# Two edits in the order of work of a grouped attention block: when a turn's output weights are split, and where the value product stands on TensorE

## The chip, the core and the metric

The kernel runs on one core of a Trainium2 chip. Its time is device microseconds of one execution; the figure given for a kernel is the median of its runs. The core has five engines with a queue each: TensorE (PE), VectorE (DVE), ScalarE (ACT), GpSimd (POOL) and SyncE (SP), which here issues DMAs. Each engine executes its own instructions in the order in which they stand, and waits on semaphores that the others raise.

## The reference

Eight layers in a row on an activation of 2 x 512 tokens x 512: attention and feed-forward blocks, each behind a layer norm and added to its input. The change is in the third, an attention with 32 query heads of width 128 that share 8 key and value heads:

```python
q = (hidden_states @ Wq.T).reshape(bsz, q_len, N_HEADS, HEAD_DIM).transpose(0, 2, 1, 3)
...
q = q * cos + _rotate_half(q) * sin
...
scores = jnp.einsum('bhqd,bhkd->bhqk', q, k) * scale
scores = jnp.where(causal[None, None], scores, jnp.asarray(-1000000000.0, dt))
attn = jax.nn.softmax(scores, axis=-1)
out = jnp.einsum('bhqk,bhkd->bhqd', attn, v)
out = out.transpose(0, 2, 1, 3).reshape(bsz, q_len, N_HEADS * HEAD_DIM)
return out @ Wo.T
```

All of it is float32. Products whose result must be near float32 are made of three matmuls: each operand is held as a high part (rounded to the type fp32r by ScalarE's copy) and a low part (what is left, by a subtraction on VectorE or GpSimd). This is what "split" means here.

## The kernel before

The function is `attn0b_block`. Its first part makes keys and values of all heads and stores them in DRAM. The main loop then goes through 8 turns. A turn `i` has one key and value head and its group of 4 query heads; it goes through 8 tiles of 128 queries (4 of each of the 2 sequences), so there are 64 tiles, `at` = 0 to 63. A tile has two rounds `r` = 2at and 2at+1, of two heads each. The tile with place `qt` in its sequence sees (qt+1) x 128 keys, so most of its shapes are 128, 256, 384 or 512 columns wide.

Every engine has its own loop over `at` from -4 to 65, and its own list, written out by hand, of what it does in one pass. I call a pass "iteration at". The work is staged over iterations:

- TensorE in iteration at: `score(2at)`; `project_queries(c)` with c = at+4, one head's queries of a coming turn, 12 matmuls into the PSUM bank `aux`; `turn(2at-1)`, which transposes normalised probabilities into `turned`; `score(2at+1)`; `project_output(at-2)`, 12 matmuls into the same bank `aux`; `turn(2at)`; `times_v(at-1)`, the value product into the one PSUM bank `out`, (qt+1) matmuls of 512 columns in float32, which the trace records as two each.
- VectorE: `output_lo(at-2)`, `maximum(2at)`, `rotate(c)` (three multiplications that read `aux`), `invert(2at)`, `copy_first(2at-1)`, `maximum(2at+1)`, `add_output(at-2)`, `invert(2at+1)`, `copy_first(2at)`, `query_lo(c)`.
- ScalarE: `output_hi(at-2)`, two exponentials of round 2at, `copy_second(2at-1)`, `query_hi(c)`, two exponentials of round 2at+1, `copy_second(2at)`, and in some iterations `query_weights_hi`.
- GpSimd: key loads for the next turn in two iterations of eight, `scale(2at-1)`, `add_rotated(c)`, `scale(2at)`, and in some iterations `query_weights_lo`.
- SyncE: DMAs for values, query weights and output weights of a coming turn.

The `copy_first` and `copy_second` of a round take the transposed probabilities of its two heads out of PSUM. `times_v(at-1)` waits for all four copies of its tile (`s_copied`) and for `output_lo` of the tile before (`s_olo`), since `out` is one bank. `project_output(at-2)` waits for `output_lo(at-2)` and, as `aux` is shared, for `rotate(c)` (`s_rope`). `project_queries(c)` waits for the low part of its head's query weights (`s_wqlo`); for the four first heads of each turn but the first, `query_weights_hi` on ScalarE and `query_weights_lo` on GpSimd split these at the end of the iteration before, which is the case at the end of iterations 8i+3 to 8i+6. `project_output` of a turn's first tile, in iteration 8i+2, waits for the split of the turn's output weights (`s_wolo`), which is done once a turn in four pieces: `output_weights_hi` on ScalarE, which waits until the former turn's last output product has ended (`s_e`), and `output_weights_lo` on VectorE. SyncE reloads the buffer `wo_in` after that.

Of the kernel before, what the change touches and what calls it, by code (L numbers as in the profile page):

```python
# [27 lines left out]
TILES = BATCH * SEQ // P  # L28
# [13 lines left out]
def pair(hi, lo, *idx):  # L42
    return hi[idx], lo[idx]
# [1070 lines left out]
def attn0b_block(nc, m, d, prefix):  # L1114
# [5 lines left out]
    G, TURNS, HD, ROT = 4, 8, 128, 64  # L1120
    PAIRS = 2
    TILES_ALL = TURNS * TILES
# [11 lines left out]
    def head_of(c):  # L1134

        i, rest = divmod(c, BATCH * G)
        return (i,) + divmod(rest, G)

    def place(r):

        at, p = divmod(r, PAIRS)
        i, t = divmod(at, TILES)
        return at, i, t // QT, t % QT, p

    with ExitStack() as ctx:
# [181 lines left out]
        def _(act):  # L1327
# [53 lines left out]
            def output_weights_hi(i, j):  # L1381
                act.wait_ge(s_wo, 16 * (i + 1))
                if i >= 1:
                    act.wait_ge(s_e, TILES * i)
                act.activation(wo_hi[:, j, :], wo_in[:, j, :], ACT.Copy).then_inc(s_wohi, 1)

            def query_hi(c):
                i, b, j = head_of(c)
                act.wait_ge(s_qadd, c + 1)
                if i >= 1:  # L1390
                    act.wait_ge(s_scores, PAIRS * (TILES * (i - 1) + QT * (b + 1)))
                act.activation(qT_hi[:, j, b, :], q_cos[:, c % 2, :], ACT.Copy).then_inc(s_qhi, 1)  # L1392

            def exponential(r, e):
                at, i, b, qt, p = place(r)
                width = (qt + 1) * P
                act.wait_ge(s_max, r + 1)
                if r >= 2:
                    act.wait_ge(s_turned, 2 * (r - 2) + e + 1)
                    act.wait_ge(s_recip, r - 1)  # L1400
                act.activation(probs[:, r % 2, e, 0:width], scores[r % 2][:, e, 0:width], ACT.Exp,  # L1401
                               bias=negmax[:, r % 2, e:e + 1], accum_out=sums[:, r % 2, e:e + 1]).then_inc(s_exp, 1)

            def copy_second(r):
                at, i, b, qt, p = place(r)
                act.wait_ge(s_turned, 2 * r + 2)
                if at >= 2:
                    act.wait_ge(s_pv, at - 1)
                act.activation(probsT[:, at % 2, 0:qt + 1, 2 * p + 1, :], turned[:, 1, 0:qt + 1, :], ACT.Copy).then_inc(  # L1409
                    s_copied[1], 1)  # L1410

            def output_hi(at):
                act.wait_ge(s_pv, at + 1)
                if at >= 2:
                    act.wait_ge(s_e, at - 1)
                act.activation(oT_hi[:, at % 2, :, :], out[:, :, :], ACT.Copy).then_inc(s_ohi, 1)

            act.wait_ge(s_proj, len(kinds))
            for at in range(FIRST, LAST + 1):
                c = at + 4  # L1420
                if at >= 2:
                    output_hi(at - 2)
                if 0 <= at < TILES_ALL:
                    exponential(2 * at, 0)
                    exponential(2 * at, 1)
                if 1 <= at <= TILES_ALL:
                    copy_second(2 * at - 1)
                if c < HEADS_ALL:
                    query_hi(c)
                if at >= 0 and at % TILES == 2 and at // TILES < TURNS:  # L1430
                    for j in range(G):
                        output_weights_hi(at // TILES, j)
                if 0 <= at < TILES_ALL:
                    exponential(2 * at + 1, 0)
                    exponential(2 * at + 1, 1)
                    copy_second(2 * at)
                i, b, j = head_of(c + 1)
                if 1 <= i < TURNS and b == 0:
                    query_weights_hi(i, j)

        @block.vector
        def _(dve):
# [48 lines left out]
            def output_weights_lo(i, j):  # L1491
                dve.wait_ge(s_wohi, G * i + j + 1)
                dve.tensor_tensor(wo_lo[:, j, :], wo_in[:, j, :], wo_hi[:, j, :].bitcast(F32),
                                  ALU.subtract).then_inc(s_wolo, 1)
# [10 lines left out]
            def query_lo(c):  # L1505
                i, b, j = head_of(c)
                dve.wait_ge(s_qhi, c + 1)
                dve.tensor_tensor(qT_lo[:, j, b, :], q_cos[:, c % 2, :], qT_hi[:, j, b, :].bitcast(F32),  # L1508
                                  ALU.subtract).then_inc(s_qlo, 1)
# [25 lines left out]
            def add_output(at):  # L1535
                dve.wait_ge(s_e, at + 1)
                dve.tensor_tensor(m.x[:, at % TILES, :], m.x[:, at % TILES, :], aux[:, :], ALU.add).then_inc(s_x, 1)  # L1537

            for at in range(FIRST, LAST + 1):
                c = at + 4  # L1540
                if at >= 2:
                    output_lo(at - 2)
                if 0 <= at < TILES_ALL:
                    maximum(2 * at)
                if c < HEADS_ALL:
                    rotate(c)
                if 0 <= at < TILES_ALL:
                    invert(2 * at)
                if 1 <= at <= TILES_ALL:
                    copy_first(2 * at - 1)  # L1550
                if at >= 0 and at % TILES == 2 and at // TILES < TURNS:
                    for j in range(G):
                        output_weights_lo(at // TILES, j)
                if 0 <= at < TILES_ALL:
                    maximum(2 * at + 1)
                if at >= 2:
                    add_output(at - 2)
                if 0 <= at < TILES_ALL:
                    invert(2 * at + 1)
                    copy_first(2 * at)  # L1560
                if c < HEADS_ALL:
                    query_lo(c)

        @block.tensor
        def _(pe):
# [65 lines left out]
            def score(r):  # L1631
                at, i, b, qt, p = place(r)
                width = (qt + 1) * P
                if qt == 0 and p == 0:
                    pe.wait_ge(s_kload[b], 32 * (i + 1))
                pe.wait_ge(s_qlo, BATCH * G * i + G * b + 2 * p + 2)
                if r >= 2:
                    pe.wait_ge(s_exp, PAIRS * (r - 1))
                keys = pair(kT_hi, kT_lo, slice(None), b, slice(0, width))
                for e in range(PAIRS):  # L1640
                    queries = pair(qT_hi, qT_lo, slice(None), 2 * p + e, b, bass.ts(qt, P))
                    into = scores[r % 2][:, e, 0:width]
                    pe.matmul(into, queries[0], keys[0], start=True, stop=False)  # L1643
                    pe.matmul(into, queries[1], keys[0], start=False, stop=False)
                    pe.matmul(into, queries[0], keys[1], start=False, stop=False)
                for e in range(PAIRS):
                    last = pe.matmul(scores[r % 2][:, e, qt * P:width], m.ident16[:, :], m.mask[:, 0, :],  # L1647
                                     start=False, stop=True)
                last.then_inc(s_scores, 1)
# [11 lines left out]
            def times_v(at):  # L1661
                i, t = divmod(at, TILES)
                b, qt = divmod(t, QT)
                for copied in s_copied:
                    pe.wait_ge(copied, PAIRS * (at + 1))
                if at >= 1:
                    pe.wait_ge(s_olo, at)
                if qt == 0:
                    pe.wait_ge(s_vload[b], 16 * (i + 1))
                for k in range(qt + 1):  # L1670
                    last = pe.matmul(out[:, :, :].rearrange("v g q -> v (g q)"), v_now[:, b, k, :],  # L1671
                                     probsT[:, at % 2, k, :, :].rearrange("p g q -> p (g q)"), start=k == 0, stop=k == qt)
                last.then_inc(s_pv, 1)

            for at in range(FIRST, LAST + 1):
                c = at + 4
                if 0 <= at < TILES_ALL:
                    score(2 * at)
                if c < HEADS_ALL:
                    project_queries(c)  # L1680
                if 1 <= at <= TILES_ALL:
                    turn(2 * at - 1)
                if 0 <= at < TILES_ALL:
                    score(2 * at + 1)
                if at >= 2:
                    project_output(at - 2)
                if 0 <= at < TILES_ALL:
                    turn(2 * at)
                if 1 <= at <= TILES_ALL:
                    times_v(at - 1)  # L1690


def attn1a_block(nc, m, d, prefix):
# [1190 lines left out]
```

## Time and profile before

| What | Value |
|---|---|
| Median of 3 runs | 2813.56 us (2797.9 to 2815.13) |
| Profiled execution | 2821.09 us, of which the span of instructions is 2819.3 us |
| Mean granted TensorE clock in it | 0.874 |
| PE busy over the span | 2327.9 us (83%), 11760 matmuls |
| DVE, ACT, POOL busy | 1500.0, 1043.6, 714.7 us |
| Main loop of the block | 660 to 1480 us of the span |

The profile is of one execution. Busy time is the time in which an engine executes; a matmul's recorded end overlaps the next one's start. An idle stretch before an instruction is given with its length and with what released it. The granted clock is TensorE's as a share of its full speed; 0.50 is the lower of its two levels, 1.2 GHz, and 1.00 the upper, 2.4 GHz. Rows of the kind `PE attn0b_aux L37` name an engine, the tile written and the line of the kernel. Lines 37 to 39 are in a helper that issues the three matmuls of a split product, so there go by the tiles: `attn0b_aux<-xnT` is a query product, `attn0b_aux<-attn0b_wo_hi` an output product.

### The profile page before, as it was taken

The numbers are of one execution on the slowest core, as the hardware profiler recorded it, in microseconds if no ns is written. First come the engines' busy times: TensorE is split into PE (matmuls) and PEld (weight loads), VectorE is DVE, ScalarE is ACT, GpSimd is POOL, SyncE is SP. The second block draws the span as 40 slices with busy tenths as digits, with TensorE's granted clock in tenths as the row PEclk, the third lists the DMA queues.
The fourth block names the chain that finished last, engine by engine and source line by source line (L and its number), as shares of the span: only waits on it lengthen the run. The fifth ranks groups of instructions, "written<-read, shape, count | busy, mean of one in ns | idle before, by whom it ended". The sixth has DMA issues, their size and how long they took to land. (4 is left out here: it accounts for less than half of the span.)

```text
span 2819.3 us, 33868 instructions
## 1 busy us (share of the span) xinstructions
PE 2327.9 (83%) x11760; PEld 1595.9 (57%) x11760; DVE 1500.0 (53%) x2637; ACT 1043.6 (37%) x2521; POOL 714.7 (25%) x857
## 2 busy tenths in 40 slices
PE   4899856886988989988995579999999766899766
PEld 3333344664766766666663456666666554554355
DVE  3656545324556555555545445555555534767442
ACT  2546611222333333333331245554555312235420
POOL 0000020343433443434321011111111113634320
PEclk8657866897999999999996699999999967989967
DMA  1000010463101101111000100000000002754200
GB/s 45 1 0 1 1 41 6 133 128 85 34 30 42 35 30 43 33 44 35 16 1 22 45 11 28 28 28 28 28 28 18 1 27 79 172 79 68 53 27 30
DMA packets 101178, 111.66 MB, mean 40 GB/s; under 512 B 42082, under 2 KB 56802, under 8 KB 99859
## 3 DMA queue, kind: packets, MB, share of 16 engines
q0 software_dynamic: 58816, 42.49, 7.8%
q1 hardware_dynamic: 42194, 67.00, 7.2%
q8 instruction: 98, 1.61, 0.2%
q14 instruction: 70, 0.57, 0.1%
HBM read 82.07 MB, written 27.26 MB: 39 GB/s over the span
## 5 line engine op out<-in xcount | busy, mean ns | idle before, releaser
L1304 POOL TENSOR_TENSOR attn0b_probs<-attn0b_probs,attn0b_recip 128x128 f32<-128x128 f32 (+3 forms) x256 | 190.7, 767 | 104.4 <-DVE attn0b_recip L1521 104.2
L1890 ACT ACTIVATE attn1a_probs<-attn1a_scores,attn1a_negmax 128x128 f32<-128x128 f32 (+3 forms) x256 | 132.8, 523 | 176.0 <-DVE attn1a_negmax L2008 176.0
L975 DVE TENSOR_REDUCE attn0a_negmax<-attn0a_by_query 128x2 f32<-128x1024 f32 x128 | 151.9, 1220 | 64.4 <-PE attn0a_by_query L1054 64.3
L1401 ACT ACTIVATE attn0b_probs<-attn0b_scores,attn0b_negmax 128x128 f32<-128x128 f32 (+3 forms) x256 | 132.0, 520 | 121.2 <-DVE attn0b_negmax L1514 121.1
L37 PE MATMUL attn0b_aux<-attn0b_wo_hi,attn0b_oT_hi 128*128 128x512 f32 x256 | 113.6, 444 | 69.7 <-DVE attn0b_q_sin L1503 33.3
L1297 POOL TENSOR_TENSOR attn0b_q_cos<-attn0b_q_cos,attn0b_q_sin 128x512 f32<-128x512 f32 x64 | 82.0, 1282 | 330.3 <-DVE attn0b_q_sin L1503 330.3
L149 PE MATMUL ln_turned<-ident_f,ln_xn 128*128 128x128 f32 x256 | 67.8, 432 | 98.9 <-DVE ln_xn L121 98.9
L1671 PE MATMUL attn0b_out<-attn0b_probsT,attn0b_v_now 128*128 128x512 f32 x320 | 148.4, 594 | 0.0
L1829 POOL TENSOR_TENSOR attn1a_q_tok<-attn1a_part_a,attn1a_part_b 128x256 f32<-128x256 f32 x64 | 47.3, 739 | 349.5 <-DVE attn1a_part_b L2033 349.5
L2008 DVE TENSOR_REDUCE attn1a_negmax<-attn1a_scores 128x2 f32<-128x256 f32 (+3 forms) x128 | 105.6, 825 | 53.2 <-PE attn1a_scores L2208 50.9
L1066 PE MATMUL attn0a_by_key<-attn0a_shifted,attn0a_keys 32*128 32x512 f32 x256 | 116.8, 625 | 17.6 <-ACT probsT_odd L922 9.0
L2220 PE MATMUL attn1a_turned<-ident_f,attn1a_probs 128*128 128x128 f32 x640 | 114.2, 276 | 17.9 <-DVE attn1a_probsT L2016 16.1
L1643 PE MATMUL attn0b_scores<-attn0b_kT_hi,attn0b_qT_hi 128*128 128x128 f32 (+3 forms) x256 | 112.7, 440 | 17.8 <-DVE attn0b_qT_lo L1508 17.8
L149 PEld LDWEIGHTS ln_turned<-ident_f,ln_xn 128*128 128x128 f32 x256 | 46.9, 219 | 119.6 <-DVE ln_xn L121 119.6
L1537 DVE TENSOR_TENSOR x_resident<-x_resident,attn0b_aux 128x512 f32<-128x512 f32 x64 | 44.0, 688 | 126.2 <-PE attn0b_aux L39 126.2
L39 PE MATMUL attn0b_aux<-attn0b_wo_lo,attn0b_oT_hi 128*128 128x512 f32 x256 | 108.1, 422 | 0.0
L2220 PEld LDWEIGHTS attn1a_turned<-ident_f,attn1a_probs 128*128 128x128 f32 x640 | 75.9, 140 | 56.4 <-ACT attn1a_probs L1890 24.3
L38 PE MATMUL attn0b_aux<-attn0b_wo_hi,attn0b_oT_lo 128*128 128x512 f32 x256 | 107.4, 419 | 0.0
L1392 ACT ACTIVATE attn0b_qT_hi<-attn0b_q_cos 128x512 fp32r<-128x512 f32 x64 | 40.4, 632 | 180.3 <-POOL attn0b_q_cos L1297 180.3
L1514 DVE TENSOR_REDUCE attn0b_negmax<-attn0b_scores 128x2 f32<-128x256 f32 (+3 forms) x128 | 104.3, 815 | 4.4 <-PE attn0b_scores L1647 4.4
L1409 ACT ACTIVATE attn0b_probsT<-attn0b_turned 128x128 f32<-128x128 f32 (+3 forms) x128 | 56.1, 438 | 131.8 <-PE attn0b_turned L1658 131.6
L37 PE MATMUL attn0b_aux<-xnT,attn0b_wq_hi 128*128 128x512 f32 x240 | 101.8, 424 | 3.1 <-POOL attn0b_wq_lo L1272 3.1
(375 smaller groups left out, 6547.6 us busy)
## 6 DMA issues: line engine op xcount, KB each, us to landing
attn0b_wq_in<-in_b_q SPq DMA_DIRECT2D x8, 1024.0 KB, 5.4
attn0b_wo_in<-in_b_o SPq DMA_DIRECT2D x8, 1024.0 KB, 5.5
attn1a_wo_in<-in_b_o SPq DMA_DIRECT2D x8, 1024.0 KB, 5.2
attn1b_k_mix<-attn1b_k_spread POOLq DMA_DIRECT2D x32, 192.0 KB, 3.7
attn1b_q_mix<-attn1b_q_spread POOLq DMA_DIRECT2D x32, 192.0 KB, 4.6
attn0b_w_in<-in_b_kv SPq DMA_DIRECT2D x5, 1024.0 KB, 5.5
ffn_w<-in_ffn_w SPq DMA_DIRECT2D x4, 1024.0 KB
attn0b_vals<-attn0b_v_out SPq DMA_DIRECT2D x16, 256.0 KB, 5.7
```

The source lines that it names most:

```text
L37: pe.matmul(out, lhs[0], rhs[0], start=start, stop=False)
L38: pe.matmul(out, lhs[1], rhs[0], start=False, stop=False)
L39: return pe.matmul(out, lhs[0], rhs[1], start=False, stop=stop)
L149: last = pe.transpose(turned[t % 2][:, k, :], xn[:, t % 2, k * P:(k + 1) * P], m.ident[:, :])
L975: dve.tensor_reduce(into, by_query[g % 2][:, :, :], AX.X, ALU.max, negate=True).then_inc(s_max, 1)
L1066: pe.matmul(by_key[u % 2][:, :], keys[rows, bass.ts(b * QT + kt, P)], shifted[rows, step % 2, :], start=True, stop=True).then_inc(s_by_key, 1)
L1304: pool.tensor_tensor(x, x, recip[:, r % 2, e:e + 1].broadcast_to([P, (qt + 1) * P]), ALU.mult).then_inc(s_scaled, 1)
L1401: act.activation(probs[:, r % 2, e, 0:width], scores[r % 2][:, e, 0:width], ACT.Exp, bias=negmax[:, r % 2, e:e + 1], accum_out=sums[:, r % ...
L1643: pe.matmul(into, queries[0], keys[0], start=True, stop=False)
L1671: last = pe.matmul(out[:, :, :].rearrange("v g q -> v (g q)"), v_now[:, b, k, :], probsT[:, at % 2, k, :, :].rearrange("p g q -> p (g q)") ...
L1890: act.activation(probs[:, r % 2, e, 0:width], scores[r % 2][:, e, 0:width], ACT.Exp, bias=negmax[:, r % 2, e:e + 1], accum_out=sums[:, h % ...
L2220: last = pe.transpose(turned[:, k, :], probs[:, r % 2, e, bass.ts(k, P)], m.ident[:, :])
```

## The change

Two edits. First, `output_weights_hi` and `output_weights_lo` of turn i go from iteration 8i+2 to the end of iteration 8i+1, behind `copy_second(2at)` on ScalarE and behind `query_lo(c)` on VectorE. Second, on TensorE `times_v(at-1)` stands behind `score(2at+1)` and ahead of `project_output(at-2)`; before, it was the last of the iteration.

```diff
--- before.py
+++ after.py
@@ -1427,13 +1427,13 @@
                     copy_second(2 * at - 1)
                 if c < HEADS_ALL:
                     query_hi(c)
-                if at >= 0 and at % TILES == 2 and at // TILES < TURNS:
-                    for j in range(G):
-                        output_weights_hi(at // TILES, j)
                 if 0 <= at < TILES_ALL:
                     exponential(2 * at + 1, 0)
                     exponential(2 * at + 1, 1)
                     copy_second(2 * at)
+                if at >= 0 and at % TILES == 1 and at // TILES < TURNS:
+                    for j in range(G):
+                        output_weights_hi(at // TILES, j)
                 i, b, j = head_of(c + 1)
                 if 1 <= i < TURNS and b == 0:
                     query_weights_hi(i, j)
@@ -1548,9 +1548,6 @@
                     invert(2 * at)
                 if 1 <= at <= TILES_ALL:
                     copy_first(2 * at - 1)
-                if at >= 0 and at % TILES == 2 and at // TILES < TURNS:
-                    for j in range(G):
-                        output_weights_lo(at // TILES, j)
                 if 0 <= at < TILES_ALL:
                     maximum(2 * at + 1)
                 if at >= 2:
@@ -1560,6 +1557,9 @@
                     copy_first(2 * at)
                 if c < HEADS_ALL:
                     query_lo(c)
+                if at >= 0 and at % TILES == 1 and at // TILES < TURNS:
+                    for j in range(G):
+                        output_weights_lo(at // TILES, j)
 
         @block.tensor
         def _(pe):
@@ -1682,12 +1682,12 @@
                     turn(2 * at - 1)
                 if 0 <= at < TILES_ALL:
                     score(2 * at + 1)
+                if 1 <= at <= TILES_ALL:
+                    times_v(at - 1)
                 if at >= 2:
                     project_output(at - 2)
                 if 0 <= at < TILES_ALL:
                     turn(2 * at)
-                if 1 <= at <= TILES_ALL:
-                    times_v(at - 1)
 
 
 def attn1a_block(nc, m, d, prefix):
```

## Rows read from the trace of the kernel before

**Rows 1.** Busy time by stretch; columns: PE, PEld, DVE, ACT, POOL (instructions), granted clock, DMA.
```profile
660.00:1480.00 820.00, 736.68 (x3467) 548.98 (x3465) 455.04 (x790) 303.75 (x827) 320.25 (x374) 0.96 0.10 31
900.00:905.60 5.60, 5.47 (x14) 4.24 (x15) 2.65 (x4) 1.84 (x6) 0.00 (x0) 0.50 0.40 129
```

**Rows 2.** TensorE's waits, 660 to 1480 us: total us, times, longest.
```profile
PE attn0b_aux L37 <- DVE attn0b_q_sin L1503: 33.3, 42, 1.3
PE attn0b_aux L37 <- DVE attn0b_wo_lo L1493: 33.2, 8, 4.2
...
PE attn0b_aux L37 <- POOL attn0b_wq_lo L1272: 3.1, 7, 0.4
```

**Rows 3.** Timeline, iteration 24: start, us, engine, line [idle before <-releaser].
```profile
974.03 0.31 PE L1643 MATMUL attn0b_scores<-attn0b_kT_hi,attn0b_qT_hi 128*128 128x128 f32 x1
...
974.16 1.41 DVE L1503 TENSOR_TENSOR attn0b_q_sin<-attn0b_aux,attn0b_sin_q 64x512 f32<-64x512 f32 x2
...
974.73 0.28 PE L1647 MATMUL attn0b_scores<-mask_bf,ident_bf 128*128 128x128 bf16 x2
...
975.68 0.67 DVE L1528 COPY attn0b_probsT<-attn0b_turned 128x512 f32<-128x512 f32 x1
...
975.71 0.47 PE L37 MATMUL attn0b_aux<-attn0b_wo_hi,attn0b_oT_hi 128*128 128x512 f32 x1 [0.69 <-DVE attn0b_q_sin L1503]
```

**Rows 4.** VectorE's copies by shape, 660 to 1480 us: busy, mean ns of one.
```profile
L1528 DVE COPY attn0b_probsT<-attn0b_turned 128x384 f32<-128x384 f32 x32 | 17.2, 538 | 0.0
...
L1528 DVE COPY attn0b_probsT<-attn0b_turned 128x256 f32<-128x256 f32 x32 | 12.9, 404 | 0.0
L1528 DVE COPY attn0b_probsT<-attn0b_turned 128x128 f32<-128x128 f32 x32 | 8.7, 271 | 0.0
```

**Rows 5.** Timeline, end of iteration 21 and start of 22.
```profile
942.74 0.60 PE L1658 MATMUL attn0b_turned<-ident_f,attn0b_probs 128*128 128x128 f32 x4
...
943.18 1.02 PE L1671 MATMUL attn0b_out<-attn0b_probsT,attn0b_v_now 128*128 128x512 f32 x2
943.38 0.38 ACT L1409 ACTIVATE attn0b_probsT<-attn0b_turned 128x256 f32<-128x256 f32 x1 [0.69 <-PE attn0b_turned L1658]
...
944.36 1.41 POOL L1272 TENSOR_TENSOR attn0b_wq_lo<-attn0b_wq_in,attn0b_wq_hi 128x512 fp32r<-128x512 f32 x1 [2.10 <-ACT attn0b_wq_hi L1361]
...
945.82 0.50 PE L37 MATMUL attn0b_aux<-xnT,attn0b_wq_hi 128*128 128x512 f32 x1 [0.44 <-POOL attn0b_wq_lo L1272]
```

**Rows 6.** Timeline, TensorE, second scores of iteration 23.
```profile
961.38 0.48 PE L1643 MATMUL attn0b_scores<-attn0b_kT_hi,attn0b_qT_hi 128*128 128x512 f32 x1
...
962.84 0.29 PE L1647 MATMUL attn0b_scores<-mask_bf,ident_bf 128*128 128x128 bf16 x2
```

**Rows 7.** Timeline, iterations 18 and, from 991 us, 25 and 26.
```profile
899.08 2.71 DVE L1493 TENSOR_TENSOR attn0b_wo_lo<-attn0b_wo_in,attn0b_wo_hi 128x512 fp32r<-128x512 f32 x4 [2.04 <-ACT attn0b_wo_hi L1385]
...
900.12 0.77 PE L37 MATMUL attn0b_aux<-attn0b_wo_hi,attn0b_oT_hi 128*128 128x512 f32 x1 [4.15 <-DVE attn0b_wo_lo L1493]
...
991.87 0.38 ACT L1409 ACTIVATE attn0b_probsT<-attn0b_turned 128x256 f32<-128x256 f32 x1 [0.69 <-PE attn0b_turned L1658]
...
992.44 1.00 DVE L1508 TENSOR_TENSOR attn0b_qT_lo<-attn0b_q_cos,attn0b_qT_hi 128x512 fp32r<-128x512 f32 x1
...
994.96 0.58 ACT L1401 ACTIVATE attn0b_probs<-attn0b_scores,attn0b_negmax 128x384 f32<-128x384 f32 x1 [1.62 <-DVE attn0b_negmax L1514]
...
996.78 0.69 DVE L1501 TENSOR_TENSOR attn0b_q_cos<-attn0b_aux,attn0b_cos_q 128x512 f32<-128x512 f32 x1 [1.86 <-PE attn0b_aux L39]
```

**Rows 8.** Timeline, TensorE after gaps elsewhere: this block's first part; block attn1a.
```profile
533.53 0.62 PE L37 MATMUL attn0b_scores<-attn0b_w_hi,attn0b_cT_hi 128*128 128x512 f32 x1 [2.19 <-DVE attn0b_w_lo L1445]
...
1638.15 0.63 PE L2170 MATMUL attn1a_aux<-ident_f,attn1a_q_tok 128*128 128x128 f32 x4 [1.81 <-POOL attn1a_q_tok L1829]
```

**Rows 9.** Timeline, iteration 60.
```profile
1435.40 0.48 PE L37 MATMUL attn0b_aux<-attn0b_wo_hi,attn0b_oT_hi 128*128 128x512 f32 x1
...
1435.87 0.69 DVE L1528 COPY attn0b_probsT<-attn0b_turned 128x512 f32<-128x512 f32 x1
```

## The prediction

> **What bounds the kernel now.** The change touches one of eight blocks, so I first asked for the busy time in its main loop, 820 us for 64 tiles [rows 1]. TensorE is busy for 736.68 us of them, VectorE for 455, ScalarE for 304, GpSimd for 320. The time of a tile is TensorE's work plus the waits between its groups of matmuls. Then I read those waits [rows 2]: 33.3 us in 42 places until VectorE has rotated the queries, 33.2 us in 8 places (4.15 each) until VectorE has made the low half of the output weights, 3.1 us in 7 places until GpSimd has made a low half of the query weights. An edit is worth what it takes from or adds to these waits. Last I read the timeline around one wait of each kind and asked, in the order of the code, what the instruction that now comes first would wait for. I call `at` the iteration, `c` = at+4 its head, and number the iterations in a turn 8i to 8i+7.
>
> **Part 1, the value product in front of the output product.** It adds no instruction. times_v(at-1) needs both copies of the last turned tile, copy_first(2at-1) on VectorE and copy_second(2at-1) on ScalarE. On VectorE that copy stands behind rotate(c) and invert(2at). Iteration 24 shows it [rows 3]: TensorE is through with its scores at 975.01 (974.73+0.28); the rotation ends at 975.57 (974.16+1.41); the output product, which waits for the rotation, starts 0.14 later at 975.71; the copy ends at 976.35 (975.68+0.67). Today the copy's time is covered by the output product. With the value product first, TensorE would start at 976.35+0.14 = 976.49, so 0.78 us later, and the output product afterwards finds the rotation long done. The wait for the rotation isn't hidden, it is replaced by a wait for the rotation and the copy behind it. The copy starts 0.11 after the rotation's end, so each iteration loses 0.11 plus the copy: 0.78 for 512 columns; with 0.27, 0.40 and 0.54 for 128, 256 and 384 [rows 4] it is 0.38, 0.51 and 0.65. Iterations with both a rotation and a value product: 14 of 8i and 8i+4 (512 columns), 14 of 8i+1 and 8i+5 (128), 7 of 8i+6 (256), 15 of 8i+3 and 8i+7 (384); iteration 1 is left out, and 8i+2 comes below. 14 x 0.78 + 14 x 0.38 + 7 x 0.51 + 15 x 0.65 = 10.9 + 5.3 + 3.6 + 9.8 = **29.6 us more**. The copies on ScalarE end earlier (they wait only for turn(2at-1)) and don't count.
>
> **Part 2, what the value product covered where it stood.** It was the last of an iteration, between turn(2at) and the next scores. In iterations 8i+3 to 8i+6 of seven turns, a chain starts at the end of turn(2at): copy_second(2at), query_weights_hi on ScalarE, query_weights_lo on GpSimd, and project_queries(c+1) needs it. At the end of iteration 21 [rows 5] the turning ends at 943.34, the copy starts at 943.38, GpSimd's subtraction at 944.36, and TensorE goes on at 945.82: the chain takes 2.48 us. It was covered by a value product (here the shortest, two matmuls) and the next scores, and even so 0.44 was left. After the change only the scores lie in it. Scores alone take 0.82 for 128 columns (974.03 to 975.01, less the 0.16 by which successive groups overlap, 943.34 less 943.18) and 1.59 for 512 (961.38 to 963.13, less 0.16) [rows 3, 5, 6]; for the two widths between I take 0.9 and 1.3, an estimate. TensorE starts them 0.16 before the turning's recorded end, so each loss is 2.64 less the scores: 1.82, 1.74, 1.34, 1.05, together 5.95 a turn; the 0.44+0.16 already lost goes off: 5.35, times 7 = **37.4 us more**. I take the same chain for all widths; the copy in it is 0.1 shorter or 0.2 longer, as VectorE's copies of these widths show [rows 4], which moves the sum by at most 3.
>
> **Part 3, the output weights half an iteration earlier.** The four roundings on ScalarE (output_weights_hi) now stand at the end of iteration 8i+1; behind them are output_hi and the next exponentials. The four subtractions on VectorE stand behind query_lo(c); behind them are output_lo, maximum, rotate. Their wait for the last output product of the former turn (s_e) is met: that product precedes turn(2at), which copy_second just before has waited for. SyncE's reload of wo_in, which waits for the subtractions, goes out earlier, and the second values behind it in the queue are needed only from tile 8i+4 on. So the wait of 4.15 us in front of the output product of 8i+2 goes [rows 7]. What is late next? From the turning's end in iteration 25 (0.04 before 991.87): query_lo ends at 993.44, 1.61 later. Four subtractions take 2.71 (899.08; without a gap, so no rounding held one up). Output_lo and the maximum took from 993.44 to 994.96, 1.52. The rotation could start at 1.61+2.71+1.52 = 5.84. Today it starts at 996.78, 4.95 after the turning, of which about 0.8 is the value product's two matmuls, so 4.2 without it. The rotation is 1.65 late, and the value product behind it waits about 0.7 (as today, [rows 3]) + 0.51 + 1.65 = 2.9 us. 4.15 becomes 2.9: **10 us less** over 8 turns. Between GpSimd's scaling, a subtraction took up to 1.00 (992.44) instead of 0.68; four like that would make the wait 4.2 and the gain nothing; if VectorE's series were no later than the product, the gain would be (4.15-1.2) x 8 = 24. The rows are nearest to 10.
>
> **The clock.** After each 4.15 us wait TensorE runs at 1.2 GHz: 900.00 to 905.60 has a granted clock of 0.50 [rows 1]. At half pace a 5.46 us stretch costs 2.7, or 22 us in 8 turns. Would 2.9 us of waiting still bring it down? Elsewhere in this trace a gap of 2.19 us did (the matmul behind it takes 0.62, not 0.39), and gaps of 1.81 us, repeated 4 us apart, did not (one of each kind: [rows 8]). I take it that it still falls: no change, with 22 us of gain as the other end.
>
> **The end of the loop.** From iteration 60 on there is no rotation to wait for, and TensorE has no wait today. In iteration 60 the value product would wait for the copy till 1436.70 (1435.87+0.69+0.14) instead of going on at 1435.40 [rows 9]: 1.3 lost; four such cost about 5, estimated, and the scalings no longer covered by the value product about 2, less 1 for the last outputs: **6 us more**.
>
> **Sum.** 29.6 + 37.4 - 10 + 6 = 63 us. The profiled execution took 2821.09 us, 7.5 above the median of the runs; the difference carries over: 2813.56 + 63 = 2876.6, called 2876.
>
> **The rivals.**
> First, the clock stays up in 8i+2, because 2.9 us of waiting is not enough: 22 less, 2854. For it: only one gap between 2 and 2.5 us shows a fall here. Against it: none over 1.81 us is without one.
> Second, the clock falls more often. The new waits, 1.8 before the queries and about 1.5 before the value product, lie some 5 us apart in 8i+4 and 8i+5. One more fall a turn costs 2.7 x 8 = 22: 2898. Against it speak the repeated gaps of 1.81 at full clock [rows 8]. The Trainium skill, TensorE: Matmul & The Clock Gate, section "A second HAM failure mode: psum-queue depth-cycling", tells of a kernel in which frequent short idle spells between groups of matmuls made the clock go back and forth; by that rule this rival would be the outcome, and the trace so far doesn't agree.
> Third, the chain of the query weights isn't on the path (ScalarE or GpSimd take it earlier than I think) and the clock stays up: 63 - 37 - 22 = 4, no difference, 2818. Against it: 0.44 is left of it today, with a value product in its cover.
> Fourth, on the other side, faster: the value product starts right behind the scores and covers the rotation, as its place in TensorE's order suggests. Then 33.3 goes with the rotation, 33.2 with the output weights, 22 with the clock: 2725. It is decided by when copy_first ends: it would have to be before TensorE is through with the scores, and in iteration 24 it ends 1.34 us after that, since it is queued behind the rotation [rows 3].
>
> **Chances.** Forecast 0.62 (alone 2862 to 2890), clock stays up 0.15, more falls 0.13, no chain 0.06, faster 0.04. The runs shown lie within 0.6% of each other and 1% (28 us) is about what tells a change from none. The first three are slower by more than 1%: 0.90; the fourth within it, 0.06; the fifth faster, 0.04. The range takes in the first three with the bounds of part 3 (14 less, 10 more): 2846 to 2904.
>
> **What would show it.** In the profile after: the wait of the output product for wo_lo gone, and for q_sin too; instead a wait of the value product for copy_first, some 60 places, 1.3 us each; the wait of the query product for wq_lo in 28 places and near 40 us instead of 3.1; in 8i+2 a wait near 2.9, with half clock behind it. The copies, rotations and products keep their durations. The prediction is wrong if the value product shows no wait for VectorE's copy, or if the wait for wq_lo stays under 10 us.

## The result

The changed kernel takes 2862.74 us (median of 4 runs, 2836.74 to 2877.14); before, 2805.73 us (the 3 runs above and a fourth of 2777.03 us). The ratio is 1.023, with a 95% interval of 1.016 to 1.031: slower, by 44 to 86 us. Some executions of a kernel are slower than others at a lower granted clock, and the ratios leave these out, so they differ a little from the quotients of the medians.

The spans of the two profiled executions differ by only 15.6 us (2834.9 and 2819.3), but the block with the change is longer by far more. From its first to its last instruction it took 988.5 us before (490.5 to 1479.0) and takes 1046.5 us now (448.5 to 1495.0): 58.0 us more. The difference of the spans misleads because block attn0a, which no edit touches, ran 42 us longer in the profile of before, at a lower granted clock. The two windows are that block's, before and then (with three of the changed block) after; the columns are those of [rows 1]:

```profile
30.00:390.00 360.00, 310.45 (x1400) 137.58 (x1400) 205.93 (x222) 171.67 (x307) 16.92 (x11) 0.73 0.02 7
```

```profile
618.00:1495.00 877.00, 738.12 (x3466) 543.59 (x3464) 441.05 (x790) 294.91 (x827) 321.73 (x374) 0.97 0.09 29
890.00:895.10 5.10, 4.64 (x14) 3.65 (x15) 0.61 (x2) 0.81 (x4) 3.52 (x5) 0.67 0.34 103
978.00:984.00 6.00, 5.72 (x14) 3.75 (x15) 1.09 (x2) 1.75 (x5) 2.62 (x3) 0.72 0.26 80
30.00:348.00 318.00, 266.99 (x1400) 122.89 (x1400) 204.17 (x222) 171.55 (x307) 16.94 (x11) 0.89 0.03 7
```

So from here on I compare the span of the block, not that of the kernel. The block's first part, which no edit touches either, takes 168.0 us before and 167.9 us after, so all of the 58 us lie behind the first scores of the main loop. TensorE's busy time in the main loop is 738.12 us against 736.68 [rows 1]; the loop is 58 us longer. That is waiting. TensorE's waits in the loop of the changed kernel (us in total, times, longest) answer to [rows 2]:

```profile
PE attn0b_out L1671 <- DVE attn0b_probsT L1528: 86.9, 63, 2.8
PE attn0b_aux L37 <- POOL attn0b_wq_lo L1272: 39.9, 28, 1.8
PE attn0b_turned L1658 <- POOL attn0b_probs L1304: 5.5, 7, 2.3
```

The waits for the rotation and for wo_lo (the low half of the output weights) are gone, 66.5 us in all. In their place the value product waits 86.9 us for VectorE's copy, in 63 places, and the query product 39.9 us for the low query weights (wq_lo), in 28 places, where it was 3.1 in 7.

Iteration 24, which answers to [rows 3], in order of time:

```profile
950.20 1.41 DVE L1503 TENSOR_TENSOR attn0b_q_sin<-attn0b_aux,attn0b_sin_q 64x512 f32<-64x512 f32 x2
...
950.78 0.29 PE L1647 MATMUL attn0b_scores<-mask_bf,ident_bf 128*128 128x128 bf16 x2
...
951.72 0.67 DVE L1528 COPY attn0b_probsT<-attn0b_turned 128x512 f32<-128x512 f32 x1
...
952.45 3.70 PE L1671 MATMUL attn0b_out<-attn0b_probsT,attn0b_v_now 128*128 128x512 f32 x8 [1.38 <-DVE attn0b_probsT L1528]
...
955.59 0.79 PE L37 MATMUL attn0b_aux<-attn0b_wo_hi,attn0b_oT_hi 128*128 128x512 f32 x1
```

TensorE is through with its scores at 951.07, the rotation ends at 951.61, the copy queued behind it at 952.39, and the value product starts at 952.45, after 1.38 us of waiting. The output product that follows at 955.59 waits for nothing.

The end of iteration 21, which answers to [rows 5]: turning, second copy, subtraction of the query weights, query product of iteration 22:

```profile
916.70 0.60 PE L1658 MATMUL attn0b_turned<-ident_f,attn0b_probs 128*128 128x128 f32 x4
...
917.33 0.38 ACT L1409 ACTIVATE attn0b_probsT<-attn0b_turned 128x256 f32<-128x256 f32 x1 [1.86 <-PE attn0b_turned L1658]
...
918.31 1.39 POOL L1272 TENSOR_TENSOR attn0b_wq_lo<-attn0b_wq_in,attn0b_wq_hi 128x512 fp32r<-128x512 f32 x1 [3.27 <-ACT attn0b_wq_hi L1361]
...
919.76 0.50 PE L37 MATMUL attn0b_aux<-xnT,attn0b_wq_hi 128*128 128x512 f32 x1 [1.27 <-POOL attn0b_wq_lo L1272]
```

From the end of the turning (917.30) to the query product are 2.46 us, as before. Only the scores lie in them now, and 1.27 us is waited instead of 0.44.

The end of iteration 25 and iteration 26, which answer to [rows 7]:

```profile
969.82 0.38 ACT L1409 ACTIVATE attn0b_probsT<-attn0b_turned 128x256 f32<-128x256 f32 x1 [1.89 <-PE attn0b_turned L1658]
...
970.38 1.00 DVE L1508 TENSOR_TENSOR attn0b_qT_lo<-attn0b_q_cos,attn0b_qT_hi 128x512 fp32r<-128x512 f32 x1
...
971.30 2.90 DVE L1493 TENSOR_TENSOR attn0b_wo_lo<-attn0b_wo_in,attn0b_wo_hi 128x512 fp32r<-128x512 f32 x4
...
975.60 0.68 DVE L1501 TENSOR_TENSOR attn0b_q_cos<-attn0b_aux,attn0b_cos_q 128x512 f32<-128x512 f32 x1
...
977.82 0.40 DVE L1528 COPY attn0b_probsT<-attn0b_turned 128x256 f32<-128x256 f32 x1
...
978.28 1.12 PE L1671 MATMUL attn0b_out<-attn0b_probsT,attn0b_v_now 128*128 128x512 f32 x2 [2.85 <-DVE attn0b_probsT L1528]
```

The four subtractions of the output weights (971.30) now follow query_lo, the rotation begins at 975.60, 5.82 us after the turning's end (969.78), and the value product waits 2.85 us. Behind that wait the clock falls: the window from 978.00 to 984.00 above shows 0.72, so part of it ran at 1.2 GHz. It doesn't after each such wait. In two of the seven turns with such a wait it falls instead behind the 1.80 us that the query product waits in iteration 8i+4; the window from 890.00 to 895.10, with 0.67, is one. From iteration 2 on there are 9 falls, 5 behind the 2.85 us and 4 behind the 1.80 (one of these in the first turn, one in a turn that has both), against 8 before.

### The profile page after: what moved, and what is told of

Read it like the earlier page. It is cut to its first block and busy times, and to the rows that moved or that the text cites. A ratio compares the mean times of both kernels' runs of the same rounds, so it can differ in the third digit from the quotient of the medians.

```text
span 2834.9 us, 33868 instructions
## 1 busy us (share of the span) xinstructions
PE 2285.7 (81%) x11760; PEld 1574.5 (56%) x11760; DVE 1484.0 (52%) x2637; ACT 1034.3 (36%) x2521; POOL 716.0 (25%) x857
## 5 line engine op out<-in xcount | busy, mean ns | idle before, releaser
L1671 PE MATMUL attn0b_out<-attn0b_probsT,attn0b_v_now 128*128 128x512 f32 x320 | 159.3, 629 | 87.6 <-DVE attn0b_probsT L1528 86.9
L975 DVE TENSOR_REDUCE attn0a_negmax<-attn0a_by_query 128x2 f32<-128x1024 f32 x128 | 151.2, 1219 | 37.4 <-PE attn0a_by_query L1054 37.1
L1671 PEld LDWEIGHTS attn0b_out<-attn0b_probsT,attn0b_v_now 128*128 128x128 f32 x320 | 56.3, 192 | 145.4 <-DVE attn0b_probsT L1528 98.7
L37 PE MATMUL attn0b_aux<-xnT,attn0b_wq_hi 128*128 128x512 f32 x240 | 104.3, 434 | 39.9 <-POOL attn0b_wq_lo L1272 39.9
L37 PE MATMUL attn0b_aux<-attn0b_wo_hi,attn0b_oT_hi 128*128 128x512 f32 x256 | 130.1, 508 | 1.4 <-DVE attn0b_oT_lo L1532 1.4
L1066 PE MATMUL attn0a_by_key<-attn0a_shifted,attn0a_keys 32*128 32x512 f32 x256 | 104.5, 521 | 18.2 <-ACT probsT_odd L922 9.2
L1272 POOL TENSOR_TENSOR attn0b_wq_lo<-attn0b_wq_in,attn0b_wq_hi 128x512 fp32r<-128x512 f32 x32 | 45.1, 1413 | 234.1 <-ACT attn0b_wq_hi L1361 234.1
L1643 PE MATMUL attn0b_scores<-attn0b_kT_hi,attn0b_qT_hi 128*128 128x128 f32 (+3 forms) x256 | 92.3, 361 | 14.6 <-DVE attn0b_qT_lo L1508 14.6
```

The lines of the kernel that those rows point to most:

```text
L37: pe.matmul(out, lhs[0], rhs[0], start=start, stop=False)
L975: dve.tensor_reduce(into, by_query[g % 2][:, :, :], AX.X, ALU.max, negate=True).then_inc(s_max, 1)
L1066: pe.matmul(by_key[u % 2][:, :], keys[rows, bass.ts(b * QT + kt, P)], shifted[rows, step % 2, :], start=True, stop=True).then_inc(s_by_key, 1)
```

## The experiments

"Block" is the span of block attn0b in the one profiled execution of a kernel, "loop" the part of it from the first scores of iteration 0 to the block's end. The difference of the two is the block's first part, which no edit touches: 164.8 to 170.9 us, and 176.2 us in one profile (copy ahead of rotation), where more of it ran at half clock. The ratio is to the kernel before, on the same chip, with its 95% interval. The kernel before was timed again with each group of experiments: its median was 2801.01 us (25 runs) beside the first four and 2811.16 us (16 runs) beside the last four. "Mend" stands for one of the two moves that are tried below against a wait of the changed kernel.

| Kernel | Block, us | Loop, us | Median, us | Ratio |
|---|---|---|---|---|
| before | 988.5 | 820.5 | 2805.73 | 1 |
| changed | 1046.5 | 878.6 | 2862.74 | 1.023 (1.016 to 1.031) |
| order only | 1039.6 | 870.1 | 2859.67 | 1.023 (1.011 to 1.036) |
| output weights only | 946.3 | 777.6 | 2768.41 | 0.989 (0.984 to 0.995) |
| changed, copy ahead of rotation | 977.7 | 801.5 | 2784.32 | 0.996 (0.991 to 1.002) |
| changed, query weights early | 1001.9 | 832.8 | 2829.30 | 1.009 (1.002 to 1.016) |
| changed, both mends | 940.5 | 769.7 | 2761.79 | 0.982 (0.974 to 0.990) |
| output weights only, query weights early | 938.3 | 773.5 | 2748.06 | 0.981 (0.973 to 0.990) |
| both mends, output weights in two | 920.7 | 752.8 | 2740.85 | 0.973 (0.965 to 0.981) |
| order with both mends, output weights as before | 951.0 | 784.1 | 2778.47 | 0.987 (0.981 to 0.994) |

**Which edit costs: the order alone.** The value product ahead of the output product, and nothing else:

```diff
                     score(2 * at + 1)
+                if 1 <= at <= TILES_ALL:
+                    times_v(at - 1)
                 if at >= 2:
                     project_output(at - 2)
                 if 0 <= at < TILES_ALL:
                     turn(2 * at)
-                if 1 <= at <= TILES_ALL:
-                    times_v(at - 1)
```

> The value product ahead of the output product, the output weights still split in iteration 8i+2. My theory (the waits of the prediction add up): the block's span, 988.5 us before and 1046.5 us in the profile of the change, comes to 1026 to 1048 us: the value product waits for VectorE's copy (about 60 places, some 80 us), the query product for the low query weights (28 places, about 40 us), and the wait for wo_lo falls from 4.15 to about 1.2 us in 8 places, since the value product (1.7 us) and its own wait now lie in it. So nearly all of the loss is in this edit. Rival: the loss comes from the earlier split of the output weights, which makes VectorE late in 8i+2; then the block stays within 10 us of 988 us here.

Measured: block 1039.6 us. TensorE's waits in the loop:

```profile
PE attn0b_out L1671 <- DVE attn0b_probsT L1528: 73.3, 63, 1.6
PE attn0b_aux L37 <- POOL attn0b_wq_lo L1272: 39.9, 28, 1.8
PE attn0b_aux L37 <- DVE attn0b_wo_lo L1493: 8.4, 8, 1.1
```

The loss is there without the other edit, within 7 us of that of both. The clock falls in 5 turns, each time behind the 1.80 us before the query product of 8i+4. The wait for wo_lo is 1.05 us a turn: the value product and the wait of 1.13 us in front of it now lie within the time that the output weights need. The rival is out. The early split adds 7 us to it in the block and 8.5 in the loop. The wait of 2.85 us is 0.67 us longer than these two together, which makes 5 us in 7 turns, and 34 us at half clock in place of 24 can cost 5 more.

**The other edit alone.** The output weights at the end of iteration 8i+1, as in the change, TensorE's list as before:

```diff
-                if at >= 0 and at % TILES == 2 and at // TILES < TURNS:
+                if at >= 0 and at % TILES == 1 and at // TILES < TURNS:
                     for j in range(G):
                         output_weights_hi(at // TILES, j)
```

(moved to the end of the iteration on ScalarE, and the same for output_weights_lo on VectorE).

> The output weights split at the end of iteration 8i+1, TensorE's order as before. My theory: the wait of 4.15 us turns into one of about 1.6 us (rotation 0.9 us late behind the subtractions, 0.7 that was there), 20 us less over 8 turns, and the half clock behind it (6.8 us of it per turn) goes, some 20 us more: the block falls from 988.5 to about 946 us and the kernel is 1 to 1.5% faster than before. Rival: VectorE's series (subtractions, output_lo, maximum, rotation) sets the pace just as the wait did, and the clock still falls: the block within 10 us of 988 us.

Measured: block 946.3 us, ratio 0.989.

```profile
PE attn0b_aux L37 <- DVE attn0b_q_sin L1503: 33.4, 43, 1.3
PE attn0b_aux L37 <- issue: 11.2, 8, 1.5
...
PE attn0b_aux L37 <- POOL attn0b_wq_lo L1272: 3.1, 7, 0.4
```

The wait of 4.15 us is one of 1.51 us in 7 places (11.2 us in 8). The profile names no releaser for it; in iteration 18 the product starts at 851.76, 0.10 us after the last multiplication of the rotation has ended, so the late rotation is what it waits for. The clock doesn't fall once from iteration 2 on: a turn takes 97.1 us instead of 102.4, of which 2.64 is the shorter wait and the rest the half clock that followed it. So this edit was worth 42 us of the block, and the change put it together with one that cost 51 when made alone. The sum would be +9 and the two together gave +58: what the early split brings, the new order had for the most part already brought (its wait for wo_lo was 8.4 us and not 33.2), and in that order the late rotation costs the value product 2.85 us.

**What the value product waits for.** In the changed kernel, one step moved on VectorE:

```diff
+                if 1 <= at <= TILES_ALL:
+                    copy_first(2 * at - 1)
                 if c < HEADS_ALL:
                     rotate(c)
                 if 0 <= at < TILES_ALL:
                     invert(2 * at)
-                if 1 <= at <= TILES_ALL:
-                    copy_first(2 * at - 1)
```

> The changed kernel, with VectorE's copy_first(2at-1) ahead of rotate(c) and invert(2at). My theory (the value product waits for the copy only because the copy is queued behind the rotation): the value product's waits (86.9 us) all but go, some 20 us of waits of the output product for the rotation come (near 0.8 us in iterations 8i+1 and 8i+5, near 1 us in 8i+2), the block falls by 60 to 80 us from 1046.5 us to 965 to 985 us. Rival: the rotation is then late and the output product waits as long as the value product did before; the block stays within 10 us of 1046 us.

Measured: block 977.7 us, 68.8 less than the change.

```profile
PE attn0b_aux L37 <- POOL attn0b_wq_lo L1272: 40.0, 28, 1.8
PE attn0b_out L1671 <- issue: 16.8, 12, 1.9
PE attn0b_aux L37 <- DVE attn0b_q_sin L1503: 9.1, 14, 0.7
```

The block's first part is 8.3 us longer in this profile than in that of the change; from the first scores on the mend brought 77.1 us. The value product's 86.9 us of waiting are 16.8, and 9.1 us in 14 places came to the output product. An iteration 8i in this kernel, in order of time:

```profile
931.28 0.69 DVE L1528 COPY attn0b_probsT<-attn0b_turned 128x512 f32<-128x512 f32 x1 [1.55 <-PE attn0b_turned L1658]
...
931.89 0.68 DVE L1501 TENSOR_TENSOR attn0b_q_cos<-attn0b_aux,attn0b_cos_q 128x512 f32<-128x512 f32 x1
...
932.41 3.67 PE L1671 MATMUL attn0b_out<-attn0b_probsT,attn0b_v_now 128*128 128x512 f32 x8
```

The copy (931.28) precedes the rotation, and the value product starts at 932.41, while the rotation runs, which it now covers. I had expected the wait of 8i+2 to be the output product's, near 1 us, and it is not. There the value product waits 1.88 us, for another copy:

```profile
954.20 0.29 PE L1647 MATMUL attn0b_scores<-mask_bf,ident_bf 128*128 128x128 bf16 x2
954.65 0.41 DVE L1528 COPY attn0b_probsT<-attn0b_turned 128x256 f32<-128x256 f32 x1
...
954.98 0.67 DVE L1501 TENSOR_TENSOR attn0b_q_cos<-attn0b_aux,attn0b_cos_q 128x512 f32<-128x512 f32 x1
...
955.89 0.38 ACT L1409 ACTIVATE attn0b_probsT<-attn0b_turned 128x256 f32<-128x256 f32 x1
...
956.37 1.96 PE L1671 MATMUL attn0b_out<-attn0b_probsT,attn0b_v_now 128*128 128x512 f32 x4 [1.88 <-issue]
```

TensorE is through with its scores at 954.49, VectorE's copy ends at 955.06, and the value product starts only at 956.37, right behind ScalarE's copy_second (955.89 to 956.27). That one stands behind the exponentials, those behind the maximum, and that behind VectorE's four subtractions.

**What the value product no longer covers.** In the changed kernel, one step moved on ScalarE:

```diff
                     exponential(2 * at + 1, 1)
+                i, b, j = head_of(c + 1)
+                if 1 <= i < TURNS and b == 0:
+                    query_weights_hi(i, j)
+                if 0 <= at < TILES_ALL:
                     copy_second(2 * at)
```

> The changed kernel, with query_weights_hi on ScalarE ahead of copy_second(2at), so that it no longer waits for the end of turn(2at). My theory: the 28 waits for the low query weights (39.9 us) go, nothing takes their place, the block falls by about 40 us (to about 1006 us), by up to 10 more if the clock falls less often. Rival: with that wait gone the first turning of the next iteration waits instead for GpSimd's scaling, which stands behind the query weights in its queue; the block falls by less than 15 us.

Measured: block 1001.9 us, 44.6 less than the change (45.8 from the first scores on).

```profile
PE attn0b_out L1672 <- DVE attn0b_probsT L1529: 85.7, 63, 2.8
PE attn0b_turned L1659 <- POOL attn0b_probs L1304: 6.3, 7, 3.1
```

No wait for the query weights is left, the value product's stay as they were (85.7), and no other takes their place. The clock now falls behind the value product's wait of 2.84 us in 8i+2 in 7 of 7 turns, so there is no less half clock than in the change (37.5 us against 34.1, between the first and the last value product).

**Both mends.** The two edits above together, in the changed kernel.

> The changed kernel with VectorE's copy_first(2at-1) ahead of the rotation and with query_weights_hi ahead of copy_second(2at). My theory (the two waits are independent and add up): the block falls from 977.7 us (the first mend alone) by the 40.0 us of waits for wq_lo to about 938 us, 108 us below the change, and the kernel is 1.5 to 2% faster than before. Rival: the waits for wq_lo gave VectorE the time to be early, and without them the output product waits for the rotation or the turning for GpSimd; then the block stays over 955 us.

Measured: block 940.5 us, 106.0 less than the change; the two mends alone gave 68.8 and 44.6, together 113.4. Ratio 0.982.

```profile
PE attn0b_out L1672 <- issue: 20.4, 18, 1.9
PE attn0b_aux L37 <- DVE attn0b_q_sin L1504: 9.1, 14, 0.6
PE attn0b_turned L1659 <- POOL attn0b_probs L1304: 7.6, 7, 2.5
```

By the blocks the two add up to within 8 us, but that flatters them, because of the longer first part in the profile of the first mend. From the first scores on the mends alone gave 77.1 and 45.8 us, together 122.9, and both gave 108.9. So they are independent to within 14 us, and the second brought 32 us to the kernel with the first, not the 40 of the theory; that the block came within 3 us of 938 is partly luck. Two of the reasons can be read: the value product has a new wait of 0.57 us in 8i+4 of seven turns, and the clock falls behind its wait of 1.87 us in 8i+2 in 5 of 7 turns, where with the first mend alone it fell behind none of these. The rest of the value product's waits, 0.73 to 0.88 us in four places, is at the loop's end.

**How far the old order gets.** The early output weights in the old order, and query_weights_hi early too:

> The output weights split early, TensorE's order as before, and query_weights_hi ahead of copy_second(2at). My theory: only the 7 waits of 0.44 us for wq_lo (3.1 us) are there to be had in this order; the block falls from 946.3 to about 943 us and the kernel is 1.2 to 1.5% faster than before. Rival: the earlier rounding delays copy_second(2at) and with it the first value product, and the block does not fall.

Measured: block 938.3 us, 8.0 less; 3.9 of these lie ahead of the first scores. The 0.44 us waits are gone, and the rest stands:

```profile
PE attn0b_aux L37 <- DVE attn0b_q_sin L1504: 33.0, 40, 1.3
PE attn0b_aux L37 <- issue: 11.2, 8, 1.5
```

**The remaining wait of 8i+2.** Both mends, and the output weights in two halves:

```diff
                 if at >= 0 and at % TILES == 1 and at // TILES < TURNS:
-                    for j in range(G):
+                    for j in range(2):
                         output_weights_hi(at // TILES, j)
...
+                if at >= 0 and at % TILES == 2 and at // TILES < TURNS:
+                    for j in range(2, G):
+                        output_weights_hi(at // TILES, j)
                 if c < HEADS_ALL:
                     query_hi(c)
```

(the same on VectorE, the second half behind invert(2at)).

> Both mends, and of the four pieces of the output weights two are split at the end of iteration 8i+1 and two in 8i+2, ahead of query_hi(c) on ScalarE and behind the rotation on VectorE. My theory: the wait of 1.88 us of the value product in 8i+2 is VectorE's lateness behind four subtractions (2.71 us); with two in its place it falls to about 0.5 us, and the block to 926 to 931 us. Rival: the two later pieces reach TensorE too late, the output product waits for them as long as the value product did, and the block stays at 938 us.

Measured: block 920.7 us, ratio 0.973, the fastest of all.

```profile
PE attn0b_out L1678 <- issue: 11.9, 18, 0.9
PE attn0b_aux L37 <- DVE attn0b_q_sin L1507: 9.1, 14, 0.7
```

The wait in 8i+2 is 0.67 us, and no turn has a fall of the clock behind its waits any more; a turn takes 92.5 us, against 95.2 with the four pieces together (93.5 in the two turns without a fall). The block is shorter than expected: the theory had counted only the wait (8 us as measured) and not the 5 falls, which cost some 8 us more, and the first part was 3 us shorter than in the profile with the four pieces together.

**The early split in the new order, once more.** The old place of the output weights, with the new order and both mends:

> TensorE's new order with both mends, the output weights split in iteration 8i+2 as before. My theory: the value product has no wait, the output product of 8i+2 waits about 2.9 us for wo_lo in 8 places (4.15 less the value product's 1.7, plus the 0.4 by which the rotation is later), and a wait of that size brings the clock down in most turns: the block at 946 to 962 us. Rival: the place of the split doesn't matter once the other waits are gone, and the block is at 938 us as in the kernel with both mends.

Measured: block 951.0 us, ratio 0.987.

```profile
PE attn0b_aux L37 <- DVE attn0b_wo_lo L1494: 23.4, 8, 2.9
PE attn0b_aux L37 <- DVE attn0b_q_sin L1504: 9.1, 14, 0.7
...
PE attn0b_out L1672 <- issue: 7.2, 11, 0.9
```

The wait for wo_lo is 2.93 us, and the clock falls behind 7 of the 8 waits. The value product is not quite without a wait: it has 0.57 us in seven iterations 8i+4 and some 0.8 us in four places at the loop's end. The early split is worth 10.5 us of the block here (951.0 to 940.5), in two halves 30.3; from the first scores on it is 14.4 and 31.3. By the ratios the split in one is not apart from the old place (0.982 and 0.987, the intervals overlap).

## Why the prediction was right

The forecast was 63 us more, 2876 us in a range of 2846 to 2904. The block has 58.0 more and the median is 2862.74, 57 above that of before, which a fourth run had brought down by 8. The ends of the range aren't quite the sums they were said to be (2854 less 14 is 2840, and 2898 plus 10 is 2908); the result lies inside either way. Each step, by its measured size:

- The value product waits for the rotation and the copy behind it: as forecast, and the third experiment shows that it is the queue and not the copy itself. The gaps in 8i, 8i+1, 8i+6 and 8i+7 are 1.38, 1.55, 1.12 and 0.70 against 0.69, 1.25, 0.70 and 0.15, so 0.69, 0.30, 0.42 and 0.55 more, 25 us over the 50 places and not 29.6. Each is 0.09 smaller than forecast: the value product starts 0.06 behind the copy, and I had carried over the 0.14 that the output product needs behind the rotation.
- The uncovered chain of the query weights: 39.9 us in 28 places, which is 1.80, 1.70, 1.27 and 0.94 a turn plus the overlap of 0.16 in each, so 6.35 against 5.95 forecast; less the 0.60 lost before, 40 us over 7 turns and not 37.4. The fourth experiment, in which these waits go and none takes their place, shows the same chain.
- The output weights: 4.15 us became 2.85, forecast 2.9. VectorE's series was ready to rotate 5.82 us after the turning, forecast 5.84.
- The clock: the number of falls is as forecast (9 for 8), their place and length aren't. Four stand behind the new wait of 1.80 us, which I had held to be safe by the repeated gaps of 1.81 us in another block [rows 8]; two of the seven waits of 2.85 us have none. All but one last 3.4 us and not 6.8. So this term, set to nothing, gave some time back. Between the first and the last value product TensorE worked for 33 us at half clock in place of 48 (the half clock itself lasted 34 and 58 us, but before, part of it lay in the waits); half of the difference is 7. Of the two rivals each was right in places, and neither as a whole. The Trainium skill's section named in the prediction (TensorE: Matmul & The Clock Gate, "A second HAM failure mode: psum-queue depth-cycling") would have the many short waits make the clock go back and forth. In part it did: 4 of the 9 falls stand behind a wait of 1.80 us. But in 3 of 7 turns that wait had none, and over the loop there was less half clock than before, not more: the mean granted clock is 0.97 and was 0.96 [rows 1].
- The end of the loop: from the first scores of iteration 60 to the block's end 55.4 us (1439.61 to 1495.0) against 46.3 (1432.66 to 1479.0), so 9 more, forecast 6. The value product waits 4.1 us there in five places (forecast about 5, in four), the turning 2.8 for the scalings (forecast 2), and the last output product 0.6 less (forecast 1); for the other 2.6 us the trace names no wait.

Sum: 25 + 40 - 10 - 7 + 9 = 57, of the 58 measured. The mechanism held in each of the prediction's three parts. That the sum came within 5 us is partly luck: 4.6 us less in part 1 of the prediction and 7 less in the clock stand against 3 more each in part 2 and at the end of the loop. Of the rivals, the one on the other side had the right mechanism under a condition that isn't met: once copy_first precedes the rotation, the value product does cover it, and with the query weights out of the way too the kernel is 1.8% faster than before, with the output weights in two 2.7%.

## What to carry to other kernels

A step that is moved forward in one engine's list is worth what its inputs allow: look up behind what its last input is queued on the other engine, and move that first. And before a long step is taken from a place, ask what chain it covered there; here it was the larger of the two losses, in iterations that the edit didn't seem to concern. Two edits that aim at the same stretch of time need not add up, so each is to be timed alone: here one was worth 1.1% by itself and was hidden behind the loss of the other.

## What the runs showed of the hardware

Which wait brings the clock down isn't told by its length alone. With the wait of 4.15 us it fell in 8 of 8 turns, for 6.8 us (in iteration 18 at 898.92, before the wait's end at 900.12); behind 2.93 us in 7 of 8, for 3.4 us in most; behind 2.85 us in the changed kernel in 5 of 7, and behind 2.84 us at the same place, with the query weights early, in 7 of 7. The wait of 1.80 us before the query product of 8i+4 was followed by a fall in 4 of 7 turns of the changed kernel, in 5 of 7 with the order alone, in 1 of 7 with the copy ahead of the rotation. The value product's 1.88 us in 8i+2 had none in 7 turns of that last kernel, and the same wait of 1.87 us had 5 in 7 with both mends. The three kernels without a wait over 1.6 us from iteration 2 on had no fall behind any of these waits. But 1.6 us is no safe length either. At the end of the loop, in iteration 63, the waits are 1.10, 0.34 and 0.73 us with short turnings between them. There the clock fell in four kernels (order only, either mend alone, both mends), and in three with the same waits it didn't (the changed kernel, both mends with the weights in two, order with both mends). The kernel with the copy ahead of the rotation:

```profile
1411.30 0.66 PE L1658 MATMUL attn0b_turned<-ident_f,attn0b_probs 128*128 128x128 f32 x4 [1.10 <-POOL attn0b_probs L1304]
...
1413.68 5.33 PE L1671 MATMUL attn0b_out<-attn0b_probsT,attn0b_v_now 128*128 128x512 f32 x8 [0.73 <-issue]
```

The granted clock is at its lower level from 1413.62 on for 3.4 us, and the value product takes 5.33 us where the same eight matmuls took 3.67 at 932.41. So what stood in the trace before (1.81 us without, 2.19 us with one) was no boundary between them, only two cases. What else decides it, these runs don't show.

The other surprise was how far an untouched block can move a span: attn0a took 318 to 364 us over the ten profiled executions, at granted clocks of 0.89 and 0.73 in the two windows shown. That is close to the size of the effect studied.
